# Router scores from the output product, and rotated halves swapped by DMA, in a routed attention and expert layer

### What does this kernel compute?

```python
# x: (32, 256, 128) f32; 16 heads of width 8; 8 segments of 32 tokens; 8 experts, 128 -> 512 -> 128
q, kv = x @ Wq, x @ Wkv                          # split into heads
q  = q * cos + rotate_half(q) * sin              # rotate_half: [-x2, x1] of the two halves of a head
kv = kv * cos + rotate_half(kv) * sin
# each segment attends to itself (causal) and to the segment before it; keys are also the values
out0 = attend(first segment)  @ Wo0 + bo0
out1 = attend(other segments) @ Wo  + bo
x = layernorm(x + concat(out0, out1))
expert_id = argmax(x @ wr + br)                  # one expert for each token
y = gelu(x @ w1[e] + b1[e]) @ w2[e] + b2[e]      # e = expert_id of the token
return layernorm(x + y)
```

### What was edited?

1. The swap of the two halves of each head (`stream_shuffle` on DVE) is done, from the third batch on, by SP: `by_sin` is written twice into a DRAM buffer, and read back four rows further on into a new tile `by_swap`.
2. The router's scores come out of the output product as eight more columns: `wo` and `wo0` are widened by their product with a centred `wr`, the residual's part is a product of `xT` with `wr`, and a group's scores are then scaled by `rstd` on DVE. The transposition of normalised rows on PE, its copy on ACT and the `route` product go. A setup ahead of the first unit makes the extra columns.
3. The conversion of row positions to integers (`positions`) moves from DVE to ACT.
4. In the second stage, `b2` comes with each tile's `w1` transfer (322 KB in place of 258 KB), so that DVE no longer loads the expert's number into a register; `normalise2` of a tile moves from two slots behind to the end of the next slot.
5. `xT` has 6 buffers in place of 2, `resid` and `rstd` 8 in place of 4; POOL adds the halves behind `normalise` and `send`.

```diff
 # sync
+            def swap_write(b):
+                sp.wait_ge(rot_made, b + 1)
...
+                for copy in range(2):
+                    sp.dma_start(swap_rows[b % 2, :, HD * copy:HD * copy + HD],
+                                 by_sin[:, :, :].rearrange("p a n -> p (a n)")).then_inc(swap_out, 16)
+            def swap_read(b):
+                sp.wait_ge(swap_out, 32 * (b - 1))
+                sp.wait_ge(q_ready, b)
+                sp.dma_start(by_swap[:, :, :].rearrange("p a n -> p (a n)"),
+                             swap_rows[b % 2, :, HD // 2:HD // 2 + HD]).then_inc(swap_in, 16)
             for b in range(BATCHES):
                 spread_v(b)
+                if b + 2 < BATCHES:
+                    swap_write(b + 2)
                 if b + 3 < BATCHES:
                     load_turned(b + 3)
                 if b + 2 < BATCHES:
                     sp.wait_ge(x_bias_ready, b + 1)
                     sp.dma_start(x_in[:, b % 2], x_rows[b + 2]).then_inc(x_loaded[b % 2], 16)
+                    swap_read(b + 2)
 # tensor
-                if u >= 2:
-                    pe.wait_ge(row_ready, u - 1)
-                    pe.transpose(M1[:, R_AT:R_AT + P], row[:, (u - 2) % ROWS, 0:P], ident)
...
-                if u >= 2:
-                    route(u - 2, turned_sb[:, u % 2, 1])
...
+                pe.matmul(M1[:, O_AT + P:O_AT + OUT], xT[:, b % X_RING, c * P:(c + 1) * P], wr_centred[:, :],
+                          start=False, stop=True, skip_group_check=True).then_inc(out_made, 1)
 # vector, first stage
+            def scale_score(g):
+                units = slice(4 * (g % 2), 4 * (g % 2) + 4)
+                dve.wait_ge(rstd_ready, 4 * g + 4)
+                dve.tensor_tensor(scaled[:, :, :], resid[:, units, P:OUT], rstd[:, units].to_broadcast([P, 4, 8]),
+                                  ALU.mult).then_inc(scaled_ready, 1)
-                if k % 2 == 0 and (k + 4) // 2 < BATCHES:
-                    swap_halves((k + 4) // 2)
-                if g0 is not None:
-                    positions(g0)
 # vector, second stage
-                e = dve.value_load(tile_e_i[0:1, bass.ds(t, 1)], min_val=0, max_val=EXPERTS - 1)
-                dve.tensor_tensor(rows_b2[:, j % 2], rows_in[:, j, 0:P], b2_sb[:, bass.ds(e * P, P)], ALU.add).then_inc(b2_added, 1)
+                dve.wait_ge(hid_made, t + 1)
+                dve.tensor_tensor(rows_b2[:, j % 2], rows_in[:, j, 0:P], w1_tile[:, j % W1_RING, FF + CH:], ALU.add).then_inc(b2_added, 1)
...
-                if lo >= 2:
-                    normalise2(t - 2, (j - 2) % RING)
                 if lo >= 1:
                     spread2(t - 1, (j - 1) % RING)
-                    add_b2(t, j)
-                    add_back(t, r, lo, j)
+                add_b2(t, j)
+                if lo >= 1:
                     add_eps2(t - 1, (j - 1) % RING)
...
+                add_back(t, r, lo, j)
+                if lo >= 1:
+                    normalise2(t - 1, (j - 1) % RING)
 # scalar
+                if k >= 8 and k % 4 == 0:
+                    positions((k - 8) // 4)
 # gpsimd
+                    pool.wait_ge(swap_in, 16 * (b - 1))
...
             for k in range(UNITS):
-                if k % 2 == 0 and (k + 4) // 2 < BATCHES:
-                    add_halves((k + 4) // 2)
                 if k >= 1:
                     normalise(k - 1)
                 if k >= 8:
                     send(k - 8)
+                if k % 2 == 0 and (k + 4) // 2 < BATCHES:
+                    add_halves((k + 4) // 2)
```

More of the change, by code:

```diff
@@ L34 @@
 W1_RING = 4
+W1_COLS = FF + CH + DIM
 MASKED = -1e30
@@ L37 @@
 SCALE = float(HD) ** -0.5
-O_AT, A_AT, R_AT, SCORE_AT, RANK_AT = 0, 144, 272, 400, 432
+X_RING = 6
+OUT = DIM + EXPERTS
+O_AT, A_AT, RANK_AT = 0, 144, 272
+CENTRED_AT, WO_WR_AT, WO0_WR_AT, BO_WR_AT = 384, 392, 400, 408
 CF = {}
@@ L51, in _layout @@
     return at
-NF = _layout(CF, [("cos", SEQ), ("sin", SEQ), ("ident", P), ("own8", HALF), ("tok", ROWS),
+NF = _layout(CF, [("cos", SEQ), ("sin", SEQ), ("ident", P), ("centre", P), ("own8", HALF), ("tok", ROWS),
                   ("rev", 8), ("first", 8), ("part", 1), ("half", 1), ("upto", 64), ("before", 64), ("tile", TILES)])
@@ L69, in constants @@
     put(f, CF, "ident", np.eye(P))
+    put(f, CF, "centre", np.eye(P) - 1.0 / P)
     inv_freq = (np.float32(1.0) / np.float32(10000.0) ** (np.arange(0, HD, 2, dtype=np.float32) / np.float32(HD)))
@@ L96, in constants, with layer @@
     return f, b.astype(mybir.dt.np(BF16))
-def layer(nc, x, x_t, w_qk, wo, bo, wo0, bo0, wr, br, w2, b2, cf, cb, w1b, out):
+def layer(nc, x, x_t, w_qk, wo, bo, wo0, bo0, wr, br, w2, cf, cb, w1b, out):
     ctx = ExitStack()
@@ L112, in layer @@
         k_rows = nc.dram_tensor("k_rows", [2, SEG + SEQ, 2 * SIDE], F32).ap()
+        swap_rows = nc.dram_tensor("turn_rows", [2, HEADS, 2 * HD, 2 * SEQ], F32).ap()
         x_rows = x.rearrange("b (c p) d -> b p c d", p=P)
@@ L117, in layer @@
         w_qk_sb = sb("w_qk_sb", [P, 2, P])
-        wo_sb, wo0_sb = sb("wo_sb", [P, P]), sb("wo0_sb", [P, P])
+        wo_sb, wo0_sb = sb("wo_sb", [P, OUT]), sb("wo0_sb", [P, OUT])
+        setup_t, wr_centred = sb("setup_t", [P, 3, P]), sb("wr_centred", [P, 8])
         wr_sb, br_sb = sb("wr_sb", [P, 8]), sb("br_sb", [P, 8])
         bo_sb = sb("bo_sb", [P, 2, P])
-        w1_tile = sb("w1_tile", [P, W1_RING, FF + CH])
+        w1_tile = sb("w1_tile", [P, W1_RING, W1_COLS])
         w2_sb = sb("w2_sb", [P, EXPERTS * CH * P])
-        b2_sb = sb("b2_sb", [P, EXPERTS * P])
         def cfs(name, rows=P):
@@ L134, in layer @@
         mask = cbs("mask").rearrange("p (c n) -> p c n", c=2)
-        xT = sb("xT", [P, 2, SEQ])
+        xT = sb("xT", [P, X_RING, SEQ])
         x_in = sb("x_in", [P, 2, 2, P])
-        x_bias = sb("x_bias", [P, 2, 2, P])
+        x_bias = sb("x_bias", [P, 2, 2, OUT])
         by_cos, by_sin = sb("by_cos", [P, 2, SEQ]), sb("by_sin", [P, 2, SEQ])
+        by_swap = sb("by_swap", [P, 2, SEQ])
         qT = sb("qT", [P, 2, SEQ])
@@ L149, in layer @@
         attn = sb("attn", [P, 2, P])
-        turned_sb = sb("turned_sb", [P, 2, 2, P])
-        resid = sb("resid", [P, 4, P])
+        turned_sb = sb("turned_sb", [P, 2, P])
+        resid = sb("resid", [P, ROWS, OUT])
         stats, mean_var = sb("stats", [P, 2, 6]), sb("mean_var", [P, 4, 2])
-        veps, rstd = sb("veps", [P, 4, 1]), sb("rstd", [P, 4, 1])
+        veps, rstd = sb("veps", [P, 4, 1]), sb("rstd", [P, ROWS, 1])
         row = sb("row", [P, ROWS, ROW])
-        score, at_top, keyed = (sb(n, [P, 4, 8]) for n in ("score", "at_top", "keyed"))
+        scaled, score, at_top, keyed = (sb(n, [P, 4, 8]) for n in ("scaled", "score", "at_top", "keyed"))
         top, ktop = sb("top", [P, 4]), sb("ktop", [P, 4])
@@ L186, in layer @@
         first_in, trig_in, table_in, mask_in, out_in = (sem(n) for n in ("first_in", "trig_in", "table_in", "mask_in", "out_in"))
-        w2_in, b2_in = sem("w2_in"), sem("b2_in")
-        xT_loaded = [sem(f"xT_loaded{i}") for i in range(2)]
+        w2_in = sem("w2_in")
+        xT_loaded = [sem(f"xT_loaded{i}") for i in range(X_RING)]
         x_loaded = [sem(f"x_loaded{i}") for i in range(2)]
@@ L196, in layer @@
         x_bias_ready = sem("x_bias_ready")
+        swap_out, swap_in = sem("swap_out"), sem("swap_in")
         scores_made, max_ready, shifted, scores_turned, prob_ready = (
@@ L202, in layer @@
             sem(n) for n in ("resid_ready", "stats_ready", "mv_ready", "veps_ready", "rstd_ready", "row_ready"))
+        setup_turned, setup_ready, extra_made, extra_ready, scaled_ready = (
+            sem(n) for n in ("setup_turned", "setup_ready", "extra_made", "extra_ready", "scaled_ready"))
         score_ready, top_ready, at_top_ready, keyed_ready, ktop_ready, chosen_ready = (
@@ L250, in load_turned @@
             def load_turned(b):
-                sp.wait_ge(qk_made, b - 1)
-                sp.dma_start(xT[:, b % 2], x_t[b]).then_inc(xT_loaded[b % 2], 16)
+                if b >= X_RING:
+                    sp.wait_ge(out_made, 2 * (b - X_RING) + 2)
+                sp.dma_start(xT[:, b % X_RING], x_t[b]).then_inc(xT_loaded[b % X_RING], 16)
+            def swap_write(b):
+                sp.wait_ge(rot_made, b + 1)
+                if b >= 4:
+                    sp.wait_ge(q_ready, b - 1)
+                for copy in range(2):
[6 more added lines that the diff above has]
+                             swap_rows[b % 2, :, HD // 2:HD // 2 + HD]).then_inc(swap_in, 16)
             def spread_v(b):
@@ L307, in project @@
             def project(b):
-                pe.wait_ge(xT_loaded[b % 2], 16 * (b // 2 + 1))
+                pe.wait_ge(xT_loaded[b % X_RING], 16 * (b // X_RING + 1))
                 if b == 1:
@@ L313, in project @@
                 for i in range(2):
-                    mm = pe.matmul(M0[:, i * SEQ:(i + 1) * SEQ], w_qk_sb[:, i], xT[:, b % 2], start=True, stop=True)
```

(106 more changed lines are left out.)

18 lines of the change are left out of this document (4 added, 14 removed).

### Where does the old version spend its time?

One profiled execution on the slowest core, in us unless ns is written; L12 is line 12 of the kernel. 1 busy time (PEld: TensorE's weight loads), 2 busy tenths in 40 slices (PEclk: granted clock), 3 DMA queues, 4 the chain that ended last, 5 costly groups with the idle time before them and its releaser, 6 DMA issues.

```text
span 574.7 us, 22516 instructions
## 1 busy us (share of the span) xinstructions
PE 474.5 (83%) x7815; PEld 350.7 (61%) x7816; DVE 438.3 (76%) x1406; ACT 288.6 (50%) x802; POOL 355.8 (62%) x499
## 2 busy tenths in 40 slices
PE   4699999889989989989998872198888898888870
PEld 2256666556566656666655551197777787777760
DVE  4589999999999999999999865156656565556561
ACT  4265756657566565755656520054444344344330
POOL 3245577767777767777776766336665655565663
PEclk9999999999999999999999985599999999999995
DMA  7633333333234243334334211365555555555520
GB/s 207 161 70 79 76 95 84 84 86 95 73 75 101 73 104 77 89 83 92 87 76 94 58 38 43 109 164 163 145 159 143 147 148 142 152 144 144 147 76 0
DMA packets 85160, 60.10 MB, mean 105 GB/s; under 512 B 41522, under 2 KB 72564, under 8 KB 85072
## 3 DMA queue, kind: packets, MB, share of 16 engines
q1 hardware_dynamic: 68160, 28.12, 20.9%
q10 hardware_dynamic: 12432, 21.92, 14.2%
q0 software_dynamic: 4480, 8.87, 4.6%
HBM read 44.98 MB, written 14.34 MB: 103 GB/s over the span
## 4 chain that ended last, share of the span: by engine, by line
DVE 35%; PE 16%; issue 15%; ACT 9%; POOL 9%; DVEq 7%; DMA 4%; POOLq 1%; SPq 1%; ACTq 0%
DVE neg_max L522 8%; POOL rstd L953 7%; ACT k_own L809 6%; DVEq L734 6%; DVE rows_b L735 4%; DVE sum L740 3%; DVE place_i L616 3%; PE T L356 3%; PE M L314 3%; PE M L386 2%; ACT prob_t L800 2%; DVE resid L550 2%; DVE by_sin L515 1%; DVE veps L754 1%; DVE by_sin L507 1%
## 5 line engine op out<-in xcount | busy, mean ns | idle before, releaser
L858 ACT ACTIVATE hidT<-S,w_tile 128x128 f32<-128x128 f32 x284 | 80.9, 368 | 111.1 <-PE S L468 111.1
L809 ACT ACTIVATE k_own<-k_pad,cf_sb 128x256 f32<-128x256 f32 x256 | 108.7, 503 | 1.4 <-POOL k_pad L891 1.4
L800 ACT ACTIVATE prob_t<-T 128x512 f32<-128x512 f32 x128 | 69.6, 595 | 58.0 <-PE T L356 58.0
L960 POOL DMA_INDIRECT out<-done_rows,token_i x71 | 73.2, 1032 | 21.2 <-issue 21.2
L953 POOL TENSOR_TENSOR rstd<-veps,cf_sb 128x1 f32<-128x1 f32 x71 | 40.2, 566 | 67.3 <-DVE veps L754 67.3
L904 POOL TENSOR_TENSOR rstd<-veps,cf_sb 128x1 f32<-128x1 f32 x64 | 36.2, 566 | 73.5 <-DVE veps L562 73.5
L468 PE MATMUL S<-rowsT,w_tile 128*128 128x128 f32 x568 | 81.3, 287 | 0.2 <-DVE rowsT L731 0.2
L478 PE MATMUL T<-w_sb,hidT 128*128 x568 | 80.0, 284 | 0.4 <-ACT hidT L858 0.4
L522 DVE TENSOR_REDUCE neg_max<-S 128x16 f32<-128x1024 f32 x64 | 77.7, 1214 | 2.9 <-PE S L346 2.9
L528 DVE TENSOR_TENSOR below_max<-S,neg_max 128x1024 f32<-128x1024 f32 x64 | 77.8, 1216 | 0.0
L918 POOL DMA_INDIRECT routed_rows<-row,place_i x64 | 69.1, 1080 | 12.1 <-issue 11.2
(11 more groups left out here) (100 smaller groups left out, 740.0 us busy)
## 6 DMA issues: line engine op xcount, KB each, us to landing
w_tile<-w_with_b ACTq DMA_DIRECT2D x71, 258.0 KB, 2.7
v_own<-k_rows SPq DMA_DIRECT2D x128, 72.0 KB
rows_in<-routed_rows SPq DMA_DIRECT2D x71, 66.0 KB, 2.3
k_rows<-v_rows SPq DMA_DIRECT2D x32, 144.0 KB, 3.0
xT<-x_turned SPq DMA_DIRECT2D x32, 128.0 KB, 3.5
x_in<-in_x SPq DMA_DIRECT2D x32, 128.0 KB, 3.4
out<-done_rows,token_i POOLq DMA_INDIRECT x71, 2.3
routed_rows<-row,place_i POOLq DMA_INDIRECT x64, 2.5
```

What stands on the lines that cost most here:

```text
L800: act.activation(prob_t[:, u % 2, 4 * half:4 * half + 4].rearrange("p n q -> p (n q)"), T[:, half], ACT.Exp, scale=SCALE).then_inc(prob_re ...
L809: ins = act.activation(k_own[:, b % 2, h, SEG:], k_pad[:, b % 2, SEG:], ACT.Identity, scale=cfs("own8")[:, h:h + 1])
L858: ins = act.activation(hidT[:, j % 2, c * P:(c + 1) * P], S[:, j % 2, c * P:(c + 1) * P], ACT.Gelu, bias=w1_tile[:, j % W1_RING, FF + c:FF ...
L960: nc.gpsimd.indirect_dma_start(out=out_rows, out_offset=bass.IndirectOffsetOnAxis(ap=token_i[:, j:j + 1], axis=0), in_=done_rows[:, j], in ...
```

### What were the times without the change?

| what | value |
|---|---|
| time, median of 3 runs | 576.77 us (575.83 to 577.53) |
| the profiled execution's own time | 576.57 us |
| its span | 574.7 us |
| DVE / PE / POOL / ACT busy in the span | 438.3 / 474.5 / 355.8 / 288.6 us |
| DVE / PE busy from 200 to 240 us (first stage) | 39.13 / 36.72 us of 40 |
| PE busy from 400 to 450 us (second stage) | 44.32 us of 50 |
| `by_sin` (L507), `by_cos` (L510) on DVE, one | 0.675, 0.658 us |
| additions of the halves on POOL (L891, L894), one, in the timeline at 287 us | 0.73, 0.73 us |
| issue of the four `v_own` transfers of a batch by SP (L265), in the timeline at 282 us | 1.81 us |
| two `attn` instructions (L542) eight units apart | start at 283.96 and 324.49 us |

### What happened to the run time?

The edit cost 1.2% of the run time.

The changed kernel takes 583.38 us (median of 20 runs, 576.75 to 586.46); the kernel before takes 575.98 us (20 runs, 572.48 to 578.72). The ratio is 1.012, 95% interval 1.0096 to 1.0145: slower by 1.2%. The ratio leaves out three slow runs of the changed kernel, which its median includes. The profiled execution's span went from 574.7 to 580.7 us. The two stages moved in opposite directions. A row on one tile gives the first and the last start of its instructions, so it measures a stage.

A forecast was written before the change was run, and what follows sets the result against it. The prediction took DVE, with PE close behind, to bound the first stage, and PE waiting on DVE in the second. It summed 577 - 18 - 19 + 1 = 541 us and said 542, between 524 and 562.

The forecast's parts named there:

- the swap's loop: First stage: rotation, two writes, read and two additions in single buffers follow one another, about 9 us a batch with handovers.
- POOL's new order: First stage: POOL adding the halves behind `normalise` and `send`; the prediction gave it no term and no size.
- DVE limits the first stage: First stage: DVE busy 39.13 of 40 us, PE close behind; DVE loses 2.6 us for four units, 18 us gained.
- the forecast's 0.6 us a batch: First stage: a batch falls from 10.1 to 9.5 us, times 31 is 18 us gained.
- SP's program order makes a second loop: First stage: value rows landing 3.0, four transfers' issue 1.8, write 3.5, read issue 0.45, about 9 us a batch.
- The second stage gains 19 us: Second stage: without the register load and with `normalise2` moved, a tile falls from 2.67 to about 2.4 us, 19 us gained.
- PE's own need of a tile: Second stage: PE running nearly without gaps, its 0.33 us idle gone, would take about 2.4 us a tile.
- Setup +3, end -2 us: Both ends of the kernel: the setup adds about 3 us, the shorter last scoring gives back 2.
- The way to a slower kernel: First stage: each swap transfer over 4 us, a batch 11.1 us, kernel 590 us; chance of slower 0.08.
- the prediction's loops: First stage: the swap's single-buffer loop and SP's program-order loop, each about 9 us a batch, lengthened by queueing to 9.5.

### Why was the prediction wrong?

It said 542 us, between 524 and 562, so faster; the kernel takes 583.4 us, slower by 1.2%. The main cause is that the change put two new loops of about 11.4 us a batch into a stage that took 10.06 us, each enough by itself: the swap through DRAM, and POOL adding the halves behind `normalise` and `send`. With the swap put back on DVE and POOL's order kept, the kernel took 572.8 us and a batch 11.35 us. With POOL's order put back and the DMA swap kept, 578.7 us and 11.39 us. With both put back, 514.8 us and 9.40 us. The changed kernel, with both loops, has 11.60 us. So two steps of the prediction failed: the swap's loop was sized at 9 to 9.5 us, and POOL's new order had no price at all.

- *DVE limits the first stage, and without the shuffle a batch falls to 9.5 us, 18 us gained.* The limit was read rightly: with both loops taken away a batch took 9.40 us with PE busy 38.73 and DVE 38.80 of 40 us. But that kernel has the shuffle on DVE again. It gained the forecast's 0.6 us a batch from the rest of the change, which no run takes apart; what a DVE without the shuffle would gain is not shown by any run.
- *The swap's loop is about 9 us, 9.5 with queueing.* This step failed by size. In one batch of the changed kernel the writes took 5.4 us to the read's issue (predicted 3.45; median of the batches 4.75) and the read 3.9 us to the addition (2.85; POOL was held up by the last 0.5 us of it); rotation (0.69) and additions (1.4) were as predicted. The landing times, taken from single transfers beside less traffic, were too short for two writes in a row: with POOL's order put back and one write in place of two, that step took 3.6 us and the kernel 552.3 us against 578.7.
- *SP's program order makes a second loop of about 9 us.* The loop was seen, and its terms were too small. In the kernel with POOL's order alone put back one batch had: landing of the value rows 3.8, issue 1.9, writes 5.1, read issue and wait for the next value rows 1.1 us, together 11.8 us with hardly a gap. In the kernel with both loops taken away, SP waited for its next value rows 86.8 us in 24 waits, 3.6 us of a batch of 9.4; with the DMA swap and POOL's old order it had 17.2 us in 260 left, 0.75 of 11.4. So the rest of SP's line grew from 5.8 to 10.6 us. Whether SP's line, the single buffers or POOL's waits for its scatters to land (40.8 us from 80 to 320 us) bind inside the DMA swap is not settled. Putting the writes ahead of the `v_own` transfers made `v_own` late instead (583.5 us); second buffers for `by_sin` and `by_cos` were not tried.
- *POOL's new order* was in the diff and had no term in the sum; this step was put at nothing without a reason. It moves the addition from behind the odd unit's scatter to behind the even unit's, one `normalise` and one scatter later, and that `normalise` waits for DVE's `veps`: in the changed kernel POOL sat idle 72.5 us in 41 waits for `veps` from 80 to 320 us, more than any other wait, where it was 45.3 us in 47 waits before. In the kernel with both loops taken away, the addition into `k_pad` began 3.0 us before ACT used it; with the shuffle back and the new order kept, ACT waited 2.39 us for it, in front of its exponentials.
- *The second stage gains 19 us.* It gained 34: a tile fell from 2.61 to 2.12 us, not to 2.4. The mis-sized term was PE's own need of a tile, taken as the old tile less its gap. The old rows showed durations that overlap; in the changed kernel the small first products of four tiles start at 471.88, 473.78, 475.88 and 477.92 us, 1.9 to 2.1 us apart. With DVE's order in the second stage put back a tile took 2.20 us in one run, so the register load, which stood in a loop from DVE through POOL's `rstd` and back, and the new way of `b2` were most of it. The chain of waits from 450 to 500 us, before and after, shows the limit move from that loop to PE:

```profile
by line: issue 26.8%; POOL rstd L953 20.3%; DVEq L734 18.7%; DVE rows_b L735 10.9%; DVE sum L740 9.6%; DVE veps L754 5.6%; DVE token_i L743 2.6%; DVEq L735 2.1%; POOLq L959 1.5%; DVE done_rows L758 1.2%; DVE stats L745 1.1%; POOLq L952 0.6%
```

```profile
by line: PE S L500 45.9%; PE T L510 39.3%; ACT hidT L900 7.3%; PE M L490 4.5%; issue 1.8%; ACTq L905 1.5%
```

- *Setup +3, end -2 us.* The first `attn` came 2.5 us earlier, not later; between the stages 1.6 us were gained. The end of the launch is 3.9 us shorter, which no run here takes apart.
- *The way to a slower kernel, 11.1 us a batch and 590 us,* is nearly what happened (11.6 us, 583.4 us), and it was given 0.08. Its reason was that each of the swap's transfers takes over 4 us. To landing, one write alone took 3.3 us and the read 3.5 us (medians), and POOL's order was not in it, so the nearness of the number is in part luck. Both of the prediction's loops had been put within 1.1 us of the old batch, from landing times read at 87 GB/s of traffic, where the changed kernel has 143.

Sum of the trace: 48.4 - 34.4 - 2.5 - 1.6 - 3.9 = +6.0 us, which is the difference of the spans.

### What carries over to other kernels?

When work moves from a full engine to a DMA round trip, add up what the issuing engine already waits for in one period: here SP had 3.6 us free in a batch of 9.4, and with the swap the rest of its line grew by 4.8 us. Price each move in program order in the diff, on engines that are not the limit too: POOL, busy 62% of the span before, set the pace here because one addition was put behind work that waits for another engine. When two loops of equal length are put in together, undoing one shows almost nothing (572.8 or 578.7 us against 583.4), so cross them before calling either harmless.

### What did the runs show of the hardware?

The conversion of 4 positions a row took DVE 0.165 to 1.68 us (median 1.48) before, and ACT 0.19 us after. In the timeline before, one began at 286.75 and ended at 288.22 us, while POOL's two additions ran from 286.77 to 288.18 us; one at 327.26 us, away from such additions, took 0.17 us. The Trainium skill, "SBUF — State Buffer", section "SBUF: two separate sides", says that DVE and GpSimd share a port pair, which a DVE instruction in a two-port mode or with two SBUF inputs contends for, and that whichever starts first holds it for a whole instruction while the other is blocked. The trace agrees that one waits out the other: all 12 conversions from 80 to 320 us that ran beside the additions ended 0.03 to 0.05 us after the second. That a conversion which began 0.02 us ahead of them waited for both is not what that rule gives by the start times, and no run shows in which mode it ran.

A single write of 256 KB to DRAM landed in a median of 3.3 us in the kernel with one write. The Trainium skill, "DMA: Bandwidth & Descriptors", section "Anatomy of one DMA — SWDGE (gpsimd) path", gives a fit of 2.0 us plus bytes / 436e3 for GpSimd's transfers, an estimate of 2.6 us here; the measurement, on SP's queue beside other traffic, is longer and decides.

PE's mean granted clock from 100 to 320 us was 1.00 before, that is 2.4 GHz throughout, and 0.93 in the changed kernel, a mix of its two levels, 2.4 and 1.2 GHz. With the shuffle back and POOL's new order, PE sat idle 1.81 us for the exponentials up to 243.78 us; the granted clock was 0.50 (1.2 GHz) from 246 to 248 us, and the 16 score products begun at 244.55 took 1.68 us where other batches show 1.09. Of ten such waits from 185 to 291 us four were followed by such slower products (1.34 to 1.96 us): some waits cost more than their own length. The clock is not what sets the batch: with POOL's order back and the writes first it was 0.98, and a batch took 11.55 us.
